# Every load and store of 125 rows begun as two transfers, of 112 and of 13 rows

**Trace summary.** The page is one execution under the profiler, slowest core; times in us unless marked ns, Lnnn a source line. Parts: engine busy times, 40 slices in busy tenths (PEclk is TensorE's granted clock), DMA queues, the critical chain, the costliest instruction groups (busy, mean ns, idle before and its releaser), DMA issues. The chain is left out here.

```text
span 1242.8 us, 16939 instructions
## 1 busy us (share of the span) xinstructions
PE 1153.2 (93%) x5732; PEld 873.7 (70%) x5732; DVE 774.1 (62%) x1457; ACT 535.6 (43%) x1026; POOL 440.5 (35%) x394
## 2 busy tenths in 40 slices
PE   2899999999999899989999998996999999999994
PEld 1566656655444455457778776775899998999994
DVE  4688878728076877687787987957542356532221
ACT  5676666611067411253553643535543325443310
POOL 1033333371453011154454555653233332333330
PEclk9899999999999999989999899997899999999997
DMA  4200001041222200010000001000122222222223
GB/s 152 98 23 2 33 1 35 7 145 62 103 102 69 93 1 0 17 51 1 1 17 1 0 0 34 0 1 1 34 85 69 68 69 66 72 84 68 85 94 122
DMA packets 19741, 60.98 MB, mean 49 GB/s; under 512 B 1813, under 2 KB 5462, under 8 KB 19678
## 3 DMA queue, kind: packets, MB, share of 16 engines
q1 hardware_dynamic: 19677, 60.18, 14.5%
HBM read 55.06 MB, written 5.12 MB: 48 GB/s over the span
## 5 line engine op out<-in xcount | busy, mean ns | idle before, releaser
L1483 PE MATMUL ps<-x_hi,w_hi 128*128 128x314 f32 (+1 forms) x768 | 240.4, 313 | 7.6 <-DVE x_lo L888 7.4
L1483 PE MATMUL ps<-x_hi,w_lo 128*128 128x314 f32 (+1 forms) x768 | 237.3, 309 | 0.0
L1483 PE MATMUL ps<-x_lo,w_hi 128*128 128x314 f32 (+1 forms) x768 | 237.2, 309 | 0.0
L487 POOL TENSOR_TENSOR m_lo<-m_scratch,m_hi 125x500 fp32r<-125x500 f32 (+1 forms) x120 | 153.2, 1283 | 144.0 <-ACT m_hi L1106 142.7
L492 POOL TENSOR_TENSOR w_lo<-w_raw,w_hi 128x1024 fp32r<-128x1024 f32 x48 | 115.2, 2402 | 241.4 <-ACT w_hi L1097 241.4
L1447 PE MATMUL ps<-g_hi,m_hi 125*125 125x512 f32 x400 | 163.8, 410 | 18.1 <-POOL m_lo L487 12.3
L1447 PE MATMUL ps<-g_lo,m_hi 125*125 125x512 f32 x400 | 161.6, 404 | 0.0
L1447 PE MATMUL ps<-g_hi,m_lo 125*125 125x512 f32 x400 | 161.3, 403 | 0.0
L798 DVE TENSOR_TENSOR m_scratch<-m_scratch,arena_low 125x500 f32<-125x500 f32 (+1 forms) x120 | 131.0, 1109 | 42.4 <-ACT m_scratch L1131 42.4
L1483 PEld LDWEIGHTS ps<-x_hi,w_hi 128*128 128x128 f32 x768 | 146.2, 190 | 10.8 <-DVE x_lo L888 5.5
L1483 PEld LDWEIGHTS ps<-x_lo,w_hi 128*128 128x128 f32 x768 | 146.8, 191 | 0.0
(11 more groups left out here) (156 smaller groups left out, 1813.3 us busy)
## 6 DMA issues: line engine op xcount, KB each, us to landing
w_raw<-in_W_ffn SPq DMA_DIRECT2D x48, 512.0 KB, 3.6
arena_high<-in_x SPq DMA_DIRECT2D x10, 500.0 KB
arena_high<-in_rhs SPq DMA_DIRECT2D x8, 512.0 KB, 4.0
arena_low<-in_rhs SPq DMA_DIRECT2D x8, 512.0 KB, 3.6
arena_low<-in_x SPq DMA_DIRECT2D x1, 2500.0 KB
arena_low<-in_x SPq DMA_DIRECT2D x5, 500.0 KB
out_x<-arena_low SPq DMA_DIRECT2D x1, 2500.0 KB
arena_high<-in_W SPq DMA_DIRECT2D x1, 2048.0 KB, 8.1
```

The source lines that it names most:

```text
L487: pool.tensor_tensor(m_lo[0:TN, p % RING, m], m_scratch[0:TN, p % RING, m], m_hi[0:TN, p % RING, m].bitcast(F32), ALU.subtract).then_inc(l ...
L1483: last = pe.matmul(bank(2 * b + g, cn, 128), lhs[b][:, w], rhs_s[operand][:, k, c0:c0 + cn], start=(k == 0 and j == 0), stop=(k == KD - 1 ...
```

**Old kernel.**

| | before |
|---|---|
| median of 3 runs | 1240.17 us (1239.34 to 1240.38) |
| profiled execution, its own time | 1244.59 us |
| its span | 1242.8 us, mean granted clock 0.97 |
| TensorE busy | 1153.2 us (93%) |
| VectorE / ScalarE / GpSimd busy | 774.1 / 535.6 / 440.5 us |
| DMA over the span | 60.98 MB, mean 49 GB/s |
| w_raw loads (128 rows, 512 KB), issue to landing | median 3.6 us |
| 236 to 420 us: GpSimd waits for x / for rhs loads | 36.5 us / 24.9 us |
| 236 to 420 us: ScalarE waits for rhs loads | 32.1 us |
| 236 to 420 us: TensorE's waits, all | 7.0 us on ScalarE's rounding (L1050), 0.8 and 0.7 us on others; none on a transfer |

**Reference program.**

```python
x = x + gnn0(layernorm(x), edges, edge_weight)      # 1024 -> 500 -> 1024
    # h = sigmoid(x @ wenc.T + benc); agg = segment_sum((h @ conv)[src] * w, dst)
    # (agg + h @ lin.T) @ wdec.T + bdec
x = x + int8_ffn(layernorm(x), rhs)                  # rows and columns scaled, rounded, multiplied
x = x + gnn1(layernorm(x), W1, b1, Wg, bg, edges)    # x1 = x @ W1 + b1, four steps of tanh-weighted sums
x = x + ffn1(layernorm(x), W_r, W_k, W_v, mu_r, mu_k)# sigmoid(xr @ W_r.T) * (relu(xk @ W_k.T)**2 @ W_v.T)
```

**Patch.** A helper `move_rows` begins a transfer as two: rows 0 to 111 and rows 112 to 124, each adding 16 to the same semaphore, and every wait on such a transfer asks for 32 in place of 16. It is used for all transfers with 125 rows on the chip's side: edges, x tiles, conv, lin, wdec, the broadcast rows, and the four stores. Transfers of 128 rows (wenc, rhs, W1, w_raw, mu) and the small benc and bg are unchanged, and so is the order.

```diff
+ROWS = [(0, 112), (112, TN)]
+LANDED = 16 * len(ROWS)
...
+        def move_rows(sp, to, of, landed):
+            for a, b in ROWS:
+                sp.dma_start(to[a:b], of[a:b]).then_inc(landed, 16)
...
-            sp.dma_start(e_int[:, 0, :], src).then_inc(ld_edges, 16)
-            sp.dma_start(e_int[:, 1, :], dst).then_inc(ld_edges, 16)
-            sp.dma_start(e_w, edge_w).then_inc(ld_edges, 16)
+            move_rows(sp, e_int[:, 0, :], src, ld_edges)
+            move_rows(sp, e_int[:, 1, :], dst, ld_edges)
+            move_rows(sp, e_w, edge_w, ld_edges)
...
-                sp.dma_start(xin[t % XIN], x_t[:, t, :]).then_inc(ld_x[t % XIN], 16)
+                move_rows(sp, xin[t % XIN], x_t[:, t, :], ld_x[t % XIN])
...
-            sp.dma_start(wdec, wdec_t.rearrange("(k p) m -> p k m", p=TN)).then_inc(ld_dec, 16)
+            move_rows(sp, wdec, wdec_t.rearrange("(k p) m -> p k m", p=TN), ld_dec)
...
-            sp.dma_start(x_staged, x_t[:, 0:STAGED, :]).then_inc(ld_staged, 16)
+            move_rows(sp, x_staged, x_t[:, 0:STAGED, :], ld_staged)
...
-                    sp.dma_start(X[:, t, :], x_t[:, t, :]).then_inc(ld_X[k], 16)
+                    move_rows(sp, X[:, t, :], x_t[:, t, :], ld_X[k])
...
-                sp.dma_start(out_t[:, nodes, columns], X[:, nodes, columns]).then_inc(stored, 16)
+                move_rows(sp, out_t[:, nodes, columns], X[:, nodes, columns], stored)
...
-            sp.wait_ge(stored, 16 * (1 + len(STORES)))
+            sp.wait_ge(stored, LANDED * (1 + len(STORES)))
...
-            dve.wait_ge(ld_edges, 48)
+            dve.wait_ge(ld_edges, 3 * LANDED)
...
-                dve.wait_ge(ld_x[t % XIN], 16 * (t // XIN + 1))
+                dve.wait_ge(ld_x[t % XIN], LANDED * (t // XIN + 1))
```

More of the change, by code:

```diff
@@ L357, in _ @@
             sp.wait_ge(ln_out, NT)
-            sp.dma_start(convw, conv.rearrange("(k p) m -> p k m", p=TN)).then_inc(ld_conv, 16)
+            move_rows(sp, convw, conv.rearrange("(k p) m -> p k m", p=TN), ld_conv)
             sp.wait_ge(mm, ENC)
-            sp.dma_start(linw, lin_t.rearrange("(k p) m -> p k m", p=TN)).then_inc(ld_lin, 16)
+            move_rows(sp, linw, lin_t.rearrange("(k p) m -> p k m", p=TN), ld_lin)
             sp.wait_ge(mm, ENC + CONV)
@@ L364, in _ @@
             sp.wait_ge(mm, LATER)
-            sp.dma_start(wdec, wdec_t.rearrange("(k p) m -> p k m", p=TN)).then_inc(ld_dec, 16)
+            move_rows(sp, wdec, wdec_t.rearrange("(k p) m -> p k m", p=TN), ld_dec)
             sp.wait_ge(edges_done, 1)
-            sp.dma_start(bdec_row, bdec.partition_broadcast(TN)).then_inc(ld_bdec, 16)
+            move_rows(sp, bdec_row, bdec.partition_broadcast(TN), ld_bdec)
             for k in range(2, KD):
@@ L385, in _ @@
             sp.wait_ge(q_turned, NT)
-            sp.dma_start(b1_row, b1.partition_broadcast(TN)).then_inc(ld_b1, 16)
+            move_rows(sp, b1_row, b1.partition_broadcast(TN), ld_b1)
             sp.wait_ge(xb_ready, NT)
-            sp.dma_start(wg_row[0], Wg[0].partition_broadcast(TN)).then_inc(ld_wg[0], 16)
+            move_rows(sp, wg_row[0], Wg[0].partition_broadcast(TN), ld_wg[0])
             sp.wait_ge(int_scaled, 2 * NT)
-            sp.dma_start(wg_row[1], Wg[1].partition_broadcast(TN)).then_inc(ld_wg[1], 16)
+            move_rows(sp, wg_row[1], Wg[1].partition_broadcast(TN), ld_wg[1])
             sp.wait_ge(g0_out, NT)
@@ L396, in _ @@
                 sp.wait_ge(dots, 2 * NT * (k - 1))
-                sp.dma_start(wg_row[k % 2], Wg[k].partition_broadcast(TN)).then_inc(ld_wg[k % 2], 16)
+                move_rows(sp, wg_row[k % 2], Wg[k].partition_broadcast(TN), ld_wg[k % 2])
             def load_weights(half, first):
@@ L465, in add_bias @@
                 pool.tensor_tensor(xt, xt, bdec_row, ALU.add).then_inc(xb_ready, 1)
-            pool.wait_ge(ld_bdec, 16)
-            pool.wait_ge(ld_staged, 16)
+            pool.wait_ge(ld_bdec, LANDED)
+            pool.wait_ge(ld_staged, LANDED)
             for t in range(STAGED):
@@ L475, in _ @@
                 if k < NT - STAGED:
-                    pool.wait_ge(ld_X[k], 16)
+                    pool.wait_ge(ld_X[k], LANDED)
                     add_bias(STAGED + k)
@@ L775, in graph_input @@
                 if t == 0:
-                    dve.wait_ge(ld_wg[0], 16)
-                    dve.wait_ge(ld_b1, 16)
+                    dve.wait_ge(ld_wg[0], LANDED)
+                    dve.wait_ge(ld_b1, LANDED)
                 dve.wait_ge(g0_mm, t + 1)
@@ L825, in next_inputs @@
                 if k + 1 < STEPS:
-                    dve.wait_ge(ld_wg[(k + 1) % 2], 16 * ((k + 1) // 2 + 1))
+                    dve.wait_ge(ld_wg[(k + 1) % 2], LANDED * ((k + 1) // 2 + 1))
                     for t in range(t0, t0 + cnt):
@@ L1281, in dense_product @@
                     if j == 0 and k == 0:
-                        pe.wait_ge(ld_conv, 16)
+                        pe.wait_ge(ld_conv, LANDED)
                         pe.wait_ge(mm_out, ENC)
@@ L1290, in dense_product @@
                         if j == CONV and k == 0:
-                            pe.wait_ge(ld_lin, 16)
+                            pe.wait_ge(ld_lin, LANDED)
                         g, m = divmod(j - CONV, MB)
@@ L1355, in turn_q @@
                 last.then_inc(q_turned, 1)
-            pe.wait_ge(ld_dec, 16)
+            pe.wait_ge(ld_dec, LANDED)
             pe.wait_ge(hout_set, 3 * MB)
```

**After the run.** Run time went down by 1.7%.

| | before | after |
|---|---|---|
| median | 1239.76 us (4 runs, 1238.74 to 1240.38) | 1218.39 us (4 runs, 1217.55 to 1221.21) |
| ratio after / before | | 0.983 (95% interval 0.981 to 0.985) |
| profiled execution, its own time | 1244.59 us | 1217.55 us |
| span of the profile | 1242.8 us | 1215.7 us |

The DMA queue's timeline gives a ledger: SyncE issues each transfer just after the event that it waits for, so the starts of the issues cut the kernel at the same places in every profile.

A forecast was written before the change was run, and what follows sets the result against it. With TensorE 93% busy, a faster transfer was taken to pay only where TensorE starves, in the front and after the last addition: 1240.2 - 7 + 0.5 - 1 - 5.5 = about 1227 us, range 1220 to 1234.

The forecast's parts named there:

- The main cause: All 125-row transfers: 5 of 16 engines carry them; 112 rows use 16, so an x tile takes about a third of 3.9 us.
- The front: Before the first chunk of edges: VectorE's waits for x go, first chunk from 58.72 to about 51.5, 7 us less.
- The end: After the last addition: SyncE's 10.5 us wait for the last store falls to 5 us, 5.5 us less.
- The middle: Between front and end: loads land earlier, TensorE waits on no transfer; of its 7.0 us on ScalarE perhaps 1 us goes.
- The strongest way to end slower: 13-row parts on one engine, or small transfers each costing a fixed 2 us in series: some 1245 us; slower given 0.02.
- the doubled issues: In the front: issuing each transfer twice, about 0.35 us per issue, takes back 0.5 us of the gain.

**Why the prediction was wrong.**

**The main cause was named rightly.** The prediction read from a DMA share of 0.32 and 124 to 130 GB/s that a transfer of 125 rows runs on 5 of the 16 DMA engines (5 is the largest number up to 16 that divides 125), and that 112 rows run on 16. With the same number of transfers, but of 115 and 10 rows, the kernel took 1238.62 us, as before (ratio 0.9994, 0.9979 to 1.0008); with 112 and 13 it took 1218.39. So it is the number of engines that the rows divide over that made the kernel 21.4 us faster, not having two transfers in flight. The Trainium skill, DMA: Bandwidth & Descriptors, section "Why a DMA increments its semaphore by 16 and not by 1", states that a transfer runs on the largest k up to 16 that divides the slowest dimension of both its access patterns; the trace agrees, with 0.32 to 0.34 for 125 and 115 rows and 0.97 to 1.05 for 112.

**The direction was right and the gain came out too small: 13 us forecast, 21.4 measured.** Two terms were sized at about half.

*The front, 7 us forecast, 14.2 measured.* The step that failed is a bound: VectorE's scalars after tile 3 need GpSimd's reduction across partitions, and the forecast had that over only at about 23.5, since the next GpSimd instruction starts then. It was over sooner: after the change the scalars, which wait for the reduction, ran at 20.54 while that next instruction still started at 23.65. The trace before had the reduction at 14.29 for 1.26 us; the gap behind it was put down to "issue", and its end tells nothing of when the reduction ended. The first four tiles therefore gained 8.5 us (29.02 to 20.54) and not 5.3. The last six gained 5.7 us more (from tile 4 to the conv issue 21.4 us before, 15.7 after), where the forecast had about 2: it put a tile at 2.9 us of VectorE, and in the trace after the change they are 2.3 us apart (normalising starts at 30.86, 33.17 and 35.49). Over six tiles that is 3.5 us, and the trace before showed it already: a tile took 2.4 us from its statistics at 42.87 to the end of its normalising, the rest was waiting for x. VectorE's waits for x fell from 16.8 to 0.3 us. With the loads of the front alone split, the trace shows 14.0 us of this gain, and the decoder and the stores as before. The time of that kernel, 10.8 us less with an interval of 7.2 to 13.9, does not tell 14 from 7 by itself, and the same front began conv at 57.8 in one execution and at 59.1 in another.

*The end, 5.5 us forecast, 10.9 measured.* The step that failed is taking the wait of 10.5 us for the last store as all that a faster store can shorten. The four stores are one backlog: 5.12 MB at 128 GB/s are 40 us, and they are begun 29 us before the last addition is over. The size of the wait said so: 8.5 us of moving at 128 GB/s are 1.1 MB, and the last store is 0.64 MB. The backlog reached into SyncE too, whose last issue began at 1227.5 and lasted to 1231.9, ahead of the 10.5 us. On 16 engines the earlier stores are done before the last is begun. The wait then fell from 10.5 to 3.1 us, where 5 were forecast, and the issue from 4.4 to 0.8 us, where nothing was; from the end of the last addition to the end of the span it took 15.3 us before and 4.3 after. With the stores alone split the kernel took 1228.21 us, 6.6 to 13.3 us less, and the stretch from the first store 33.2 us in place of 44.2.

*The middle, 1 us gained by forecast, 2.5 us lost in the trace.* "TensorE waits there on no transfer" was right and "of its 7.0 us on ScalarE perhaps 1 us goes" was not. The x tiles of the decoder landed sooner, so GpSimd's work, its additions of the bias and the scaling of rhs behind them, fell onto VectorE's normalising, whose mean rose from 0.93 to 1.34 us, and TensorE's wait on ScalarE's rounding within the decoder rose from 3.2 to 6.0 us. With those five loads whole again the mean is 0.90, the wait 3.2 and the stage 77.8 us in place of 80.5. That is one profile of each kernel; by times it is not shown (1216.5 against 1218.4 us, intervals overlapping). The Trainium skill, SBUF — State Buffer, section "Who interferes with whom", says that a VectorE tensor_scalar can run in a mode that takes two ports, and that beside GpSimd whichever of the two issues first then gets the shared pair of ports for its whole instruction. The trace agrees, with 2.76 us against 0.81 where GpSimd started 0.14 us ahead; that the operation ran in that mode no row says.

*The strongest way to end slower* was that the 13-row parts go out on one engine or cost a fixed time each, some 1245 us. It did not happen. The forecast also charged 0.5 us for the doubled issues of about 0.35 us each; no cost of theirs shows in the stretches of the traces, since SyncE waits for events in nearly every stage.

*The sum by stretches:* 14.2 + 10.9 - 2.5 - 1.1 (last FFN) is 21.5 us, beside a measured 21.4. By times the front alone gave 10.8 us and the stores alone 10.4, together 21.2. That the first sum meets the median so closely is partly luck, since it leaves out 5.6 us between the two profiled spans (products 1.7, integer product 1.2, graph steps 2.7), of which no run shows a cause in the change. The products with the edge matrices took 88.8 us before, with the stores alone split and with the decoder's tiles whole, but 87.1 with the full change, with the front alone split and with 115 and 10 rows. The graph steps took 235.7 to 236.0 us in the three kernels whose front is not on 16 engines and 230.3 to 233.1 in the three where it is; with one profile each, this may be chance or may come from the earlier start. Executions of one kernel differ as much: before took 1236.6 to 1244.6 us, and the kernel with the stores alone split 1227.7 to 1235.3. What lowers the clock in one execution and not in the next stays open. So does the last FFN's 1.1 us: 428.1 to 428.3 us in four kernels, 429.3 with the full change and with the front alone split.

**What to carry to other kernels.**

Read the DMA share while one transfer runs alone: a level near 5/16 with 125 rows, as the 0.32 here, says that the row count sets the speed, and beginning 112 of the 125 rows, a multiple of 16, as a transfer of their own removed it. Do not take the start of an engine's next instruction for the end of the one before. For the last store, count the bytes of all stores from the first one on against their rate before taking the last wait as its cost, and look how long its issue lasted. A load that lands sooner also starts another engine's work sooner; look at what that work then runs beside.

**What the runs showed of the hardware.**

- Transfers of 125 rows moved 124 to 130 GB/s in loads and 120 to 137 GB/s in stores, at a DMA share of 0.32 to 0.35. With 112 rows it was not 3.2 times as much throughout: the first store ran at 386 GB/s (share 0.99), the following stretch at 280 (share 1.00), and the loads of the front at 263 to 278 (share 1.05). The later stores have shorter rows (1 to 2 KB in place of 4), but most of what the front loads is x in rows of 4 KB, beside wenc in rows of 2 KB, so row length alone does not seem to explain it. Its cause was not tried.
- A DMA issue of SyncE took 0.3 us with a free queue, up to 5.2 us behind the backlog of stores before the change, and 7.8 us (the issue of mu_r at 41.25) behind the x tiles of the front before the change; the same issue took 0.4 us after it.
- A VectorE normalising of 125x1024 float32 took 0.81 us alone and up to 2.76 us when a GpSimd addition or scaling had begun before it; in the five such cases of the decoder after the change it ended 0.54 to 0.56 us after GpSimd did.
